# Turning the quantized FFN activations with DMA transposes instead of TensorE in a fused attention and FFN kernel

### What does this kernel compute?

```python
def bit_linear(x, w, b):
    gamma_x = clip(max(abs(x), axis=-1), 1e-05, None)
    scale_x = 127.0 / gamma_x
    x_dq = clip(round(x * scale_x), -128.0, 127.0) / scale_x
    gamma_w = clip(mean(abs(w)), 1e-05, None)
    w_dq = clip(round(w / gamma_w), -1.0, 1.0) * gamma_w
    return x_dq @ w_dq.T + b

x = x + attention(layernorm(x), ctx, seg)
n = layernorm(x)                                    # [2048, 512]
h = silu(bit_linear(n, gate_w, gate_b)) * bit_linear(n, val_w, val_b)   # [2048, 2048]
x = x + bit_linear(h, out_w, out_b)                 # [2048, 512]
```

### What does the change do?

`turn_h` leaves TensorE for the DMA queue of SyncE: one DMA transpose for each half of 8 blocks. A DMA transpose reads contiguous 16-bit elements, so `hq_out` now has two instructions on ScalarE for a half: it rounds in place, and then writes the integers, less the constant, as bfloat16 to `hq16`. `hT_out`, its PSUM banks and its bias are gone. `down` is split in halves, each waiting for its own transpose: TensorE's order for tile t is `gate_val(t, 0)`, `down(t - 2, 1)`, `gate_val(t, 1)`, `turn_xq(t + 1)`, `down(t - 1, 0)`. On ScalarE the halves of `hq_out(t - 1)` stand before `silu(t, 0)` and after `silu(t, 1)`. On VectorE `finish` and `scale_o` move behind the maximum of chunk 1, and on GpSimd the split of the scales stands ahead of the store. TensorE's loop holds one tile where it held two.

```diff
...
         vo_banks = (ps_s[0], ps_s[1], ps_pt, ps_out)
-        ps_g, ps_v, ps_tr = (ps_qa, ps_s[0]), (ps_qb, ps_s[1]), (ps_pt, ps_ol)
+        ps_g, ps_v = (ps_qa, ps_s[0]), (ps_qb, ps_s[1])
         ps_o, ps_xt = bank[6:8]
...
         h_sb = [vof[:, 2048 * n:2048 * n + 2048] for n in range(2)]
-        h_low = [h.bitcast(F16).rearrange("p (n two) -> p n two", two=2)[:, :, 0] for h in h_sb]
         s_sb = [vof[:, 4096 + 512 * n:4608 + 512 * n] for n in range(2)]
         hqT = vof[:, 5120:6144].bitcast(BF16).rearrange("p (k n) -> p k n", k=FK)
+        hq16 = vof[:, 6144:7168].bitcast(BF16)
...
             s_ready h_ready mh_part mh_done dh_done sh_done op_last
-            hq_ready tr_done hqT_ready o_done so_ready xb_ready y_ready""".split()
+            h_round hq_ready hqT_ready0 hqT_ready1 down_half so_ready xb_ready y_ready""".split()
         S = {n: sem(n) for n in names}
...
             sp.dma_start(ob_sb, out_b.partition_broadcast(P)).then_inc(S["bias_ld"], 16)
+
+            def turn_h(t, n):
+
+                sp.wait_ge(S["hq_ready"], 2 * t + n + 1)
+                wait(sp, S["down_half"], 2 * t - 1 + n)
+                sp.dma_start_transpose(hqT[:, 8 * n:8 * n + 8, :], hq16[:, 1024 * n:1024 * n + 1024]).then_inc(S[f"hqT_ready{n}"], 16)
+
+            for t in range(T):
+                for n in range(2):
+                    turn_h(t, n)
...
-            def turn_h(t, par):
-                for b in range(2):
-                    pe.wait_ge(S["hq_ready"], 2 * t + 1 + b)
-                    wait(pe, S["hqT_ready"], 2 * t - 1 + b)
-                    for k in range(8):
-                        mm = nc.tensor.transpose(ps_tr[b][:, :].bitcast(F16)[:, k * P:(k + 1) * P],
-                                                 h_low[par][:, (8 * b + k) * P:(8 * b + k + 1) * P], identh[:, :])
-                    mm.then_inc(S["tr_done"], 1)
-
-            def down(t):
-                wait(pe, S["y_ready"], t)
-                for k in range(FK):
-                    if k % 8 == 0:
-                        pe.wait_ge(S["hqT_ready"], 2 * t + k // 8 + 1)
+            def down(t, n):
+                if n == 0:
+                    wait(pe, S["y_ready"], t)
+                pe.wait_ge(S[f"hqT_ready{n}"], 16 * (t + 1))
+                for k in range(8 * n, 8 * n + 8):
                     mm = nc.tensor.matmul(ps_o[:, :], hqT[:, k, :], tern_o[:, k, :], start=(k == 0), stop=(k == FK - 1))
-                mm.then_inc(S["o_done"], 1)
-
-            def ffn(t, par, first=False, last=False):
-                if not first:
+                mm.then_inc(S["down_half"], 1)
+
+            def ffn(t, behind=2, last=False):
+                if behind:
                     gate_val(t, 0)
-                    turn_h(t - 1, 1 - par)
+                if behind == 2:
+                    down(t - 2, 1)
                 gate_val(t, 1)
...
                     turn_xq(t + 1)
-                if not first:
-                    down(t - 1)
+                if behind:
+                    down(t - 1, 0)
...
             pe.wait_ge(S["out_added"], T)
-            ffn(0, 0, first=True)
-            ffn(1, 1)
-            with pe.Fori(1, T // 2 - 1) as i:
-                ffn(2 * i, 0)
-                ffn(2 * i + 1, 1)
-            ffn(T - 2, 0)
-            ffn(T - 1, 1, last=True)
-            turn_h(T - 1, 1)
-            down(T - 1)
+            ffn(0, behind=0)
+            ffn(1, behind=1)
+            with pe.Fori(2, T - 1) as t:
+                ffn(t)
+            ffn(T - 1, last=True)
+            down(T - 2, 1)
+            down(T - 1, 0)
+            down(T - 1, 1)
...
-            def hT_out(t, b):
-                act.wait_ge(S["tr_done"], 2 * t + b + 1)
-                wait(act, S["o_done"], t)
-                nc.scalar.activation(hqT[:, 8 * b:8 * b + 8, :], ps_tr[b][:, :].bitcast(F16).rearrange("p (k n) -> p k n", k=8),
-                                     ACT.Copy, bias=-QBIAS).then_inc(S["hqT_ready"], 1)
-
             def hq_out(t, par, n):
...
                 half = h_sb[par][:, n * 1024:(n + 1) * 1024]
-                nc.scalar.activation(half, half, ACT.Identity, scale=sh, bias=magic[:, 2:3]).then_inc(S["hq_ready"], 1)
+                nc.scalar.activation(half, half, ACT.Identity, scale=sh, bias=magic[:, 0:1]).then_inc(S["h_round"], 1)
+                act.wait_ge(S["h_round"], 2 * t + n + 1)
+                wait(act, S[f"hqT_ready{n}"], 16 * t)
+                nc.scalar.activation(hq16[:, n * 1024:(n + 1) * 1024], half, ACT.Identity, bias=magic[:, 1:2]).then_inc(S["hq_ready"], 1)
...
                 if not first:
+                    hq_out(t - 1, 1 - par, 0)
                     silu(t, 0)
...
                 if not first:
-                    hT_out(t - 1, 0)
-                    hT_out(t - 1, 1)
+                    hq_out(t - 1, 1 - par, 1)
                 silu(t, 2)
...
                     xqT_out(t + 1)
-                hq_out(t, par, 0)
-                hq_out(t, par, 1)
...
             ffn(T - 1, 1, last=True)
-            hT_out(T - 1, 0)
-            hT_out(T - 1, 1)
+            hq_out(T - 1, 1, 0)
+            hq_out(T - 1, 1, 1)
...
             def ffn(t, turn=True, norms=True, stores=True):
+                if turn:
+                    split_sx(t + 1)
                 if stores:
                     scatter_y(t - 2)
-                if turn:
-                    split_sx(t + 1)
                 if norms:
...
                 dve.wait_ge(S["val_ps"], C + 1)
-                wait(dve, S["tr_done"], 2 * t - 3 + c // 2)
+                wait(dve, S["hq_ready"], 2 * t - 3 + c // 2)
                 nc.vector.scalar_tensor_tensor(out=h_sb[par][:, c * 512:(c + 1) * 512], in0=ps_v[c % 2][:, :], scalar=sgv[:, 1:2],
...
                 dve.wait_ge(S["dh_done"], t + 1)
-                wait(dve, S["hq_ready"], 2 * t)
+                wait(dve, S["h_round"], 2 * t)
                 nc.vector.reciprocal(sh, dh).then_inc(S["sh_done"], 1)
...
             def finish(t):
-                dve.wait_ge(S["o_done"], t + 1)
+                dve.wait_ge(S["down_half"], 2 * t + 2)
                 dve.wait_ge(S["xb_ready"], t + 1)
...
             def ffn(t, par, ended=2, turn=True, norms=True):
-                if ended == 2:
-                    finish(t - 2)
-                if ended:
-                    scale_o(t - 1)
                 if turn:
...
                 max_h(t, par, 1)
+                if ended == 2:
+                    finish(t - 2)
+                if ended:
+                    scale_o(t - 1)
                 if norms:
...
```

### Where does the old version spend its time?

How to read it: one execution, slowest core, us unless ns; L and a number is a source line. 1 busy time by engine, 2 the same in 40 slices (tenths; PEclk the granted TensorE clock), 3 DMA queues, 4 the chain that set the end, 5 groups by cost and what they waited for, 6 DMA issues and landing times.

```text
span 797.6 us, 16751 instructions
## 1 busy us (share of the span) xinstructions
PE 723.6 (91%) x5633; PEld 468.2 (59%) x5658; DVE 502.8 (63%) x1293; ACT 470.3 (59%) x1145; POOL 220.0 (28%) x377
## 2 busy tenths in 40 slices
PE   3865979999999999878999999999879999999994
PEld 1333467777777777556777777777434444444442
DVE  6666756566666566544665665566557777777752
ACT  0655565565565665464866776776635656666562
POOL 2053033133123223221232233231212323333231
PEclk9995999999999999997999999999999999999998
DMA  9966014414424333314243334424200000000000
GB/s 305 358 223 186 1 34 126 120 38 120 118 53 117 106 84 87 106 23 120 58 113 105 94 77 114 116 46 119 50 4 14 28 13 26 13 26 26 13 27 26
DMA packets 89426, 68.52 MB, mean 86 GB/s; under 512 B 71728, under 2 KB 74928, under 8 KB 89264
## 3 DMA queue, kind: packets, MB, share of 16 engines
q1 hardware_dynamic: 86064, 57.63, 26.5%
q0 software_dynamic: 3328, 10.49, 4.2%
HBM read 47.08 MB, written 4.19 MB: 64 GB/s over the span
## 4 chain that ended last, share of the span: by engine, by line
PE 76%; DVE 6%; issue 5%; SPq 4%; ACT 3%; POOL 2%; DMA 2%; DVEq 1%; another core or an unknown queue 0%; ACTq 0%; POOLq 0%
PE bank L529 18%; PE bank L606 13%; PE bank L624 6%; PE bank L476 5%; PE bank L518 5%; PE bank L505 5%; PE bank L507 4%; PE bank L485 2%; PE bank L411 2%; SPq L313 2%; PE bank L478 2%; PE bank L477 2%; PE bank L450 2%; PE bank L615 2%; DMA vo<-in_ctxT 1%
## 5 line engine op out<-in xcount | busy, mean ns | idle before, releaser
L529 PE MATMUL bank<-vo,win 128*128 128x512 f16 x768 | 176.2, 379 | 3.9 <-DVE win L1296 3.9
L974 POOL TENSOR_TENSOR qrt<-tA,tB 128x256 f32<-128x256 f32 x64 | 46.4, 725 | 363.1 <-DVE tB L1289 363.1
L799 ACT ACTIVATE pr_all<-bank,nm 128x96 f32<-128x96 f32 x256 | 83.6, 338 | 102.9 <-DVE nm L1323 102.9
L1308 DVE TENSOR_TENSOR psplit<-pr_all,psplit 128x384 f16<-128x384 f32 x64 | 35.7, 558 | 138.1 <-ACT psplit L774 138.1
L529 PEld LDWEIGHTS bank<-vo,win 128*128 128x128 f16 x768 | 73.0, 98 | 80.8 <-DVE win L1296 5.2
L606 PE MATMUL bank<-tern,xnT 128*128 128x512 bf16 x495 | 113.6, 380 | 1.7 <-issue 1.1
L606 PEld LDWEIGHTS bank<-tern,xnT 128*128 128x128 bf16 x512 | 47.4, 98 | 60.2 <-issue 7.3
L476 PE MATMUL bank<-qcs,projw 128*128 128x128 f16 x768 | 75.8, 221 | 3.8 <-DVE qcs L1206 3.8
L505 PEld LDWEIGHTS bank<-win,ql 128*128 128x128 f32 x512 | 74.8, 193 | 5.7 <-issue 0.3
L505 PE MATMUL bank<-win,ql 128*128 128x96 f32 x512 | 75.1, 270 | 0.0
L1447 DVE SCALAR_TENSOR_TENSOR vo<-bank,small,vo 128x512 f32<-128x512 f32 x64 | 47.9, 750 | 39.4 <-PE bank L606 34.4
(11 more groups left out here) (213 smaller groups left out, 1436.4 us busy)
## 6 DMA issues: line engine op xcount, KB each, us to landing
stage<-in_gate SPq DMA_DIRECT2D x16, 512.0 KB, 4.0
stage<-in_val SPq DMA_DIRECT2D x16, 512.0 KB, 4.7
stage<-in_outw SPq DMA_DIRECT2D x16, 512.0 KB, 5.5
vo<-in_ctxT SPq DMA_DIRECT2D x4, 1024.0 KB, 10.6
tern<-in_wo SPq DMA_DIRECT2D x1, 4096.0 KB, 24.7
stage<-in_uqT SPq DMA_DIRECT2D x1, 1536.0 KB, 14.9
x_all<-in_itok SPq DMA_DIRECT2D x1, 1024.0 KB, 5.2
pt_sb<-psplit SPq DMA_TRANSPOSE x64, 3.1
```

Source lines behind the costliest of these rows:

```text
L529: mm = nc.tensor.matmul(ps_out[:, :], ol[u % 2][:, q, j, :], vo[:, h, w, :], start=(h + w + q == 0), stop=(h == H - 1 and w == 1))
L799: ins = nc.scalar.activation(pr[u % 2][:, j * KW:(j + 1) * KW], ps_s[u % 2][:, j * KW:(j + 1) * KW], ACT.Exp, scale=SCALE, bias=nm[u % 2][ ...
```

### How long did it take before?

| | us |
|---|---|
| time, median of 3 runs (lowest, highest) | 801.19 (797.8, 808.23) |
| the profiled execution, its own time | 799.96 |
| its span in the trace | 797.6 |
| TensorE busy over the span | 723.6 (91%) |
| VectorE, ScalarE, GpSimd busy | 502.8 (63%), 470.3 (59%), 220.0 (28%) |
| TensorE busy from 700 to 720 us, in the FFN | 19.64 of 20.00 |
| VectorE, ScalarE busy from 700 to 720 us | 15.60, 11.89 of 20.00 |
| granted TensorE clock from 700 to 720 us | 1.00 |
| one Silu of 128x512 (ScalarE, L861) | 0.685 |
| one product into h, 128x512 (VectorE, L1447) | 0.750 |
| one maximum of 128x512 (VectorE, L1439) | 0.674 |
| one half of `hq_out`, 128x1024 (ScalarE, L873) | 1.234 |
| one half of `hT_out`, 128x1024 (ScalarE, L866) | 1.021 |
| the last `hq_out` begins, the last output product on VectorE begins | 781.95, 789.02 |

### What happened to the run time?

Faster: a run takes 1.0% less time than it did.

| | us |
|---|---|
| before, median of 4 runs | 802.28 |
| with the change, median of 4 runs (lowest, highest) | 795.69 (791.75, 796.68) |
| ratio to before, 95% interval | 0.9896 (0.9851 to 0.9941) |
| the profiled execution: its own time, its span | 796.35, 794.5 |

The change makes the kernel 1.04% faster (0.6% to 1.5%), about 8.3 us (4.7 to 12.0). The ratio on record is not the quotient of the two medians: they differ by 6.6 us, or 0.8%, which lies in the same interval. By the 2% rule that is the same time. The page of the kernel after: span, TensorE and the operations that changed.

A forecast was written before the change was run, and what follows sets the result against it. It took a loop through ScalarE, VectorE and `gate_val(t, 1)` to bind at 11.85 us a tile, ahead of TensorE's 11.4. Gaining 10.7 us over 15 tiles less 4 at the end nets 6.7: 794.5 us, range 785 to 803.

The forecast's parts named there:

- the 1.15 us between their start and the next products: FFN tile, TensorE: the transposes of h take 712.51 - 711.36 = 1.15 us, which the change removes.
- a loop ahead of TensorE's own 11.4 us: FFN tile: scale of h, ScalarE's rounding, compaction and Silu, VectorE's products, then `gate_val(t, 1)` bind at 11.85 us.
- TensorE's own 11.4 us: FFN tile: the time TensorE alone would need without the transposes of h, against 12.56 us before.
- The sum: One FFN tile: 3.04 + 2.5 + 0.69 + 1.5 + 0.2 + 3.79 = 11.7 us, taken as 11.85 us with VectorE's addition.
- the 0.2 for semaphores: FFN tile's loop: 0.2 us allowed in the sum for semaphores.
- the 0.15 us allowed for VectorE: FFN tile: `finish` and the statistics between chunks 1 and 2 on VectorE may add 0.1 to 0.2 us.
- the tile term: FFN: a gain of 0.7 us a tile, 10.7 us over 15 tiles.
- 4 us and off the loop: DMA transposes of h: about 4 us for 1024 columns; half 0 lands some 10 us behind X, wanted at 12.
- The forecast's way to a slower kernel: FFN: a transpose beside the scattered stores takes 8 us, TensorE waits about 2 us per tile, about 822 us; chance 0.07.
- 4 us more: Last tile: rounding and compaction pairs (5), transpose (4), eight matmuls (1.8) make about 11 us, against 7 before.

### Why was the prediction right, and which terms were off?

The forecast was 794.5 us, 6.7 us below the kernel before; measured were 795.69 us and a ratio of 0.9896 (0.9851 to 0.9941), some 8.3 us (the medians alone differ by 6.6 us). The main cause: a tile of the FFN went from 12.56 to 11.60 us, because half of the output products now fills TensorE's wait for VectorE to read chunk 1, and the transposes no longer stand behind that half. Over the FFN's tiles that is 13.7 us, and the end of the last tile gives back 5.4 us.

**What bounds the tile before.** The forecast read TensorE as the bound, "almost all of it busy", and priced the transposes at the 1.15 us between their start and the next products. That reading was wrong, and it was luck that it did no harm. The next products began 0.14 us after VectorE had read chunk 1; the transposes ran inside this wait. With the transposes moved to the DMA and the order of the output products left as it was, the tile stayed at 12.56 us, TensorE idle for 0.99 us in their place, and the kernel was slower, 1.0089 (1.0060 to 1.0118) of before. With the order changed and the transposes kept on TensorE it was 0.9989 (0.9961 to 1.0017). The two parts alone are worth 0 and 0.16 us a tile, together 0.96 us. A forecast for the DMA part by itself on the same argument would have been wrong.

**The loop that binds after.** The forecast put a loop ahead of TensorE's own 11.4 us: scale of h, rounding and compaction, Silu, two products of VectorE, gate and value products. This held, by little. Doubling one compaction of 1.15 us lengthened the tile from 11.60 to 12.78 us. Cutting it to 16 columns gave only 11.51 us, with VectorE done 0.8 us before TensorE came to need it; that is TensorE's own work. So the loop stands 0.09 us above TensorE, where the forecast had 0.45 us (11.85 for 11.4).

The sum was 11.85 us and the tile 11.60 us. Counted from the end of the second gate and value products, the terms in the trace are 3.04 until rounding begins (forecast 3.04), 2.41 for rounding and compaction (2.5), 0.81 until VectorE begins (0.69 and part of the 0.2 for semaphores), 1.41 for two products (1.5), 0.14 (the rest of the 0.2) and 3.79 (3.79). Two products in a row took 1.41 us, less than twice the single 0.75. The largest miss is the 0.15 us allowed for VectorE, whose work on the last output and on the statistics added nothing. So the tile term was mis-sized: 0.71 us forecast, 0.96 us measured.

**The transposes on the DMA.** The forecast said 4 us and off the loop; a half landed 3.0 us after its issue (median of 32). Half 0 was issued at 706.74 us and its products began at 713.05 us, so 3.3 us were to spare. The 4 us were scaled up from the 3.1 us of the attention's transposes, which the forecast took for 768 columns. They are of 1024 columns, 256 KB each, so 3.1 us was the price as it stood. The forecast's way to a slower kernel, 8 us for a transpose beside the stores and TensorE waiting in each tile, did not come up: the longest took 4.75 us, at the end. The Trainium skill's VectorE: DVE Perf Modes (The three transpose paths, Rules for kernel authors) gives 390 ns for a 128x128 block on TensorE and 1309 ns on the DMA, and advises TensorE when PSUM is an acceptable destination. Per transfer the runs agree in direction: 1.06 us for 16 blocks on TensorE, 3.0 us for 8 on the DMA. The advice would have kept the kernel that is 1% slower here, because the DMA's time lies on no path in the steady state.

**The end.** The forecast gave 4 us more, worked out as two rounded and compacted halves (5 us), a transpose (4) and eight matmuls (1.8). It was 5.4 us, by other terms. The output products of the last tile began when half 0 had landed, 2.45 + 4.75 + 0.14 = 7.3 us after rounding began, for 3.4 us before. Then all 16 took 5.2 us for 3.6: in a wait of 6.5 us the granted clock of TensorE fell from 1.00 (until 777 us) to 0.50 (from 778 us; 1.2 of 2.4 GHz), and it was 1.00 again only for the second half. The forecast left the clock out, about 1.6 us, and took half 1 for the one that ends last, which over-counted. It was luck that the errors partly cancelled, and that the misread 4 us for the transpose came nearer to this one's 4.75 us than 3.1 us would have.

The tile's gain was forecast 3.0 us too small (10.7 for 13.7) and the loss at the end 1.4 us too small, so the sum came out 1.6 us low against the ratio.

### What carries over to other kernels?

Before work is taken off an engine that looks full, check what the next instruction waited for. Here it began 0.14 us after another engine's result, with the transposes and without them: the work removed sat in a wait, and its removal alone gained nothing. Something else of the right size, ready earlier, must be moved into that place, here half of a product kept back by half a tile. A transfer that is free in the steady state still counts in full behind the last tile, together with the clock that the idle engine loses.

### What did the runs show of the hardware?

A DMA transpose of 128 x 1024 16-bit elements within SBUF landed in 3.0 us (the median in the FFN; 3.1 us in the attention). It took the DMA engines twice as long as the scattered store of as many bytes. The rows (stretch, its length, busy us of TensorE, its weight loads, VectorE, ScalarE and GpSimd, granted clock, DMA share, GB/s) are of the changed kernel; one transpose in the first three, the store in the last:

```profile
706.90:708.00 1.10, 1.10 (x7) 0.51 (x6) 0.57 (x1) 1.10 (x3) 0.30 (x2) 1.00 0.03 7
708.00:709.00 1.00, 0.97 (x9) 0.27 (x7) 1.00 (x3) 0.99 (x1) 0.00 (x0) 1.00 1.10 211
709.00:710.00 1.00, 1.00 (x8) 0.42 (x9) 1.00 (x3) 0.97 (x1) 0.00 (x0) 1.00 0.23 43
...
713.00:714.00 1.00, 1.00 (x9) 0.53 (x7) 0.97 (x2) 0.66 (x2) 1.00 (x2) 1.00 0.69 262
```

The 262 KB of the transpose took 0.03 x 1.10 + 1.10 + 0.23 = 1.36 us of all 16 engines, about 190 GB/s, and the store's 262 KB 0.69 us, about 380 GB/s. The Trainium skill's Advanced Engine Details and Errata (X-Bar Transpose) calls transposes as fast as regular DMAs, 350 to 400 GB/s; this trace does not agree for this shape.

The last tile's first transpose took 4.75 us from issue to landing in the changed kernel and 4.78 us with the output products in their old order, both issued 0.18 us after GpSimd began to issue the scattered store. Issued 1.37 us after that (with half 0's compaction done twice) or 0.66 us ahead of it (with the compaction cut to 16 columns) it took 3.06 and 3.07 us. In the changed kernel the DMA engines moved 786 KB from 777 to 781 us, as much as the store and both transposes of the last tile have together. So it shared them with other transfers; which of these delayed it, and why by 1.7 us, no run was made for.
